# Closing projection turned round: scaled weights stationary, bias by ScalarE, transposes back to tokens

### What is the reference?

```python
# o: heads' outputs, (B, T, 16, 8); z: gate from the last experts, silu'd; x: residual
norm  = maximum(mean over (B, T) of sqrt(sum over 8 of o*o), 1e-5)      # one number per head
scale = clip(gate, 0, 1) / 16                                           # one number per head
y     = sum over heads of o[head] @ Wo[head] * scale / norm + sum over heads of scale * bo[head]
out   = x + z * y                                                       # (B, T, 128)
```

### Which lines change?

- The closing projection has the scaled weights stationary: per batch two matmuls over all 512 tokens, which give channels x tokens. ScalarE copies that out of PSUM and adds the bias column, four transposes turn it back to tokens x channels, and VectorE's product, sum and the store follow. Per batch it is matmuls of batch k+1, then transposes of batch k.
- The bias matmuls (one for each tile) are gone; the bias column is made once.
- The read of the norms, their roots, the mean and the scaling of the weights are put among the last batch's pairs (SyncE at pair 17, ScalarE at 21, VectorE at 20, 25 and 29, TensorE at 24 and 28). The roots are taken on 128 partitions x 512 in place of 16 x 4096.
- The last batch's heads' outputs, x and z are used from where they stand, with no store and load.

```diff
@@ -45,7 +45,7 @@
 CONSTS = [("ident", P), ("edge", 4 * HOR), ("count_fix", HOR), ("sel_head", 2 * P), ("sel_den", P), ("sum_group", 8)]
 MASKS = [("causal_qk", P), ("causal_kq", P)]
 PASSING = [("w_gate", 2 * C)]
-LAST = [("head_row", 2 * P), ("wop", 2 * C), ("bo", C), ("gate3", 1)]
+LAST = [("head_row", 2 * P), ("wop", 2 * C), ("bo", C), ("gate3", 1), ("sum_batch", 16)]
 
 
 def columns(parts):
...
@@ -1339,7 +1340,8 @@
                 pair_load(e, b, q)
             yield
             e.wait_ge(S["b_x"], at("b_x", b, 2))
-            e.dma_start(x_dram[b], X(b)).then_inc(S["x_saved"], 16)
+            if b < B - 1:
+                e.dma_start(x_dram[b], X(b)).then_inc(S["x_saved"], 16)
             yield
             e.wait_ge(S["split3"], at("split3", b, 1))
             stack_out(e, SPL3, 16, T, q3_dram, k3_dram, "q_out3", "k_out3")
...
@@ -1378,15 +1380,19 @@
                 if p == 10:
                     yield
                     e.wait_ge(S["nrm3"], at("nrm3", b, 3))
-                    e.dma_start(o_dram[b], OS3[:, :, :]).then_inc(S["o_saved"], 16)
+                    if b < B - 1:
+                        e.dma_start(o_dram[b], OS3[:, :, :]).then_inc(S["o_saved"], 16)
                 if p == 14:
                     yield
                     e.wait_ge(S["nrm3"], at("nrm3", b, 5))
                     for h in range(2):
                         e.dma_start(n_dram[h, :, b, :], N3[32 * h:32 * h + 8, :]).then_inc(S["n_saved"], 16)
+                if b == B - 1 and p == 17:
+                    last_norms_sp(e)
             yield
             e.wait_ge(S["b_x"], at("b_x", b, 3))
-            e.dma_start(g_dram[b], GB(b)).then_inc(S["g_saved"], 16)
+            if b < B - 1:
+                e.dma_start(g_dram[b], GB(b)).then_inc(S["g_saved"], 16)
 
         def b_pool(e, b):
             yield from b_norm_pool(e, b, 2, 80)
...
@@ -1479,6 +1485,8 @@
                 if n >= 3:
                     e.wait_ge(S["av"], at("av", b, n - 2))
                 e.activation(SL[0:m, n % 3, :], PZ(0)[0:m, :], ACT.Tanh, scale=0.5).then_inc(S["sl"], 1)
+                if b == B - 1 and l == 3 and p == 21:
+                    last_norms_act(e)
...
@@ -1648,6 +1656,8 @@
                 if p < npair(l):
                     e.wait_ge(S["gated"], at("gated", b, p + 1 + (0 if l == 2 else E2 // 2)))
                 e.tensor_tensor(AV[0:m, n % 3, :], AV[0:m, n % 3, :], SL[0:m, n % 3, :], ALU.mult).then_inc(S["av"], 1)
+                if b == B - 1 and l == 3 and p in (20, 25, 29):
+                    {20: last_gates_dve, 25: last_means_dve, 29: last_weights_dve}[p](e)
...
@@ -1833,25 +1843,25 @@
                 yield
                 if p > 0:
                     down(p - 1)
+                if b == B - 1 and l == 3 and p in (24, 28):
+                    {24: last_norms_pe, 28: last_rows_pe}[p](e)
             yield
             down(npair(l))
 
 
         DTF = DT[:, :, :].rearrange("p h t -> p (h t)")
         ln = lambda k: DTF[:, lwhere[k][0]:lwhere[k][1]]
-        WOF = DTF[:, 656:656 + 2 * C].rearrange("p (h c) -> p h c", h=2)
-        WFC = DTF[:, 912:914]
-        FC = DTF[0:16, 920:928]
-        N2 = D3[0:16, 0:B * T].rearrange("p (b t) -> p b t", b=B)
-        kept = lambda k: [U, U, U, U, D, D, UU, UU][k][:, 2048 * [0, 1, 2, 3, 0, 1, 0, 1][k]:2048 * [0, 1, 2, 3, 0, 1, 0, 1][k] + 2048]
-        O3 = lambda k: kept(k)[:, 0:1024].rearrange("p (h t) -> p h t", h=2)
-        X3 = lambda k: tiles(kept(k)[:, 1024:1536])
-        Z3 = lambda k: tiles(kept(k)[:, 1536:2048])
-
-        def final_load(e, k, signal):
-            e.dma_start(O3(k), o_dram[k]).then_inc(S[signal], 16)
-            e.dma_start(X3(k), x_dram[k]).then_inc(S[signal], 16)
-            e.dma_start(Z3(k), g_dram[k]).then_inc(S[signal], 16)
+        WOF = DTF[:, 672:672 + 2 * C].rearrange("p (h c) -> p h c", h=2)
+        WFC = DTF[:, 928:930]
+        BC = DTF[:, 930:931]
+        NS = DTF[:, 931:932]
+        FC = DTF[0:16, 936:944]
+        N2 = EP[:, 0, PAD:PAD + T]
+        YS = lambda k: PP[:, k % 2, PAD:PAD + T]
+        kept = lambda k: [U, U, U, U, D, D, UU][k][:, 2048 * [0, 1, 2, 3, 0, 1, 0][k]:2048 * [0, 1, 2, 3, 0, 1, 0][k] + 2048]
+        O3 = lambda k: kept(k)[:, 0:1024].rearrange("p (h t) -> p h t", h=2) if k < B - 1 else OS3
+        X3 = lambda k: tiles(kept(k)[:, 1024:1536]) if k < B - 1 else X(k)
+        Z3 = lambda k: tiles(kept(k)[:, 1536:2048]) if k < B - 1 else GB(k)
 
         def sp_before_final(e):
             e.wait_ge(S["mix"], at("mix", B - 1, 4))
...
@@ -1859,70 +1869,98 @@
             for s in ("o_saved", "x_saved", "g_saved"):
                 e.wait_ge(S[s], at(s, B - 1, 0))
             for k in range(B - 1):
-                final_load(e, k, "fin_in")
-
-        def sp_final(e):
-            e.wait_ge(S["b_f"], at("b_f", B - 1, 3))
+                e.dma_start(O3(k), o_dram[k]).then_inc(S["fin_in"], 16)
+                e.dma_start(X3(k), x_dram[k]).then_inc(S["fin_in"], 16)
+                e.dma_start(Z3(k), g_dram[k]).then_inc(S["fin_in"], 16)
+
+        def last_norms_sp(e):
             e.wait_ge(S["n_saved"], at("n_saved", B, 0))
-            e.dma_start(N2, n_dram.rearrange("h g b t -> (h g) b t")).then_inc(S["fin_n"], 16)
-            for s in ("o_saved", "x_saved", "g_saved"):
-                e.wait_ge(S[s], at(s, B, 0))
-            final_load(e, B - 1, "fin_in7")
-            for k in range(B):
-                e.wait_ge(S["fin_dve"], 6 + 2 * k + 2)
-                e.dma_start(out[k].rearrange("(j p) c -> p j c", p=P), Z3(k)).then_inc(S["fin_out"], 16)
-            e.wait_ge(S["fin_out"], 16 * B)
-
-        def act_final(e):
+            e.dma_start(N2, n_dram.rearrange("h g b t -> (h g b) t")).then_inc(S["fin_n"], 16)
+
+        def last_norms_act(e):
             e.wait_ge(S["fin_w"], 16)
             e.wait_ge(S["fin_n"], 16)
-            e.activation(N2, N2, ACT.Sqrt, accum_out=FC[:, 0:1]).then_inc(S["fin_sqrt"], 1)
-
-        def dve_final(e):
+            e.activation(N2, N2, ACT.Sqrt, accum_out=NS).then_inc(S["fin_sqrt"], 1)
+
+        def last_gates_dve(e):
             e.wait_ge(S["fin_w"], 16)
             g = ln("gate3")[0:16, :]
             step(e, e.tensor_scalar(FC[:, 3:4], g, 0.0, 1.0, ALU.max, ALU.min))
             e.tensor_scalar(FC[:, 4:5], FC[:, 3:4], 1.0 / NH, None, ALU.mult).then_inc(S["fin_dve"], 1)
+
+        def last_norms_pe(e):
             e.wait_ge(S["fin_dve"], 1)
             e.wait_ge(S["fin_sqrt"], 1)
-            e.tensor_scalar(FC[:, 1:2], FC[:, 0:1], 1.0 / (B * T), 1e-5, ALU.mult, ALU.max).then_inc(S["fin_dve"], 1)
-            e.wait_ge(S["fin_dve"], 2)
+            e.matmul(PS(1)[0:16, 0:1], ln("sum_batch"), NS, start=True, stop=True)
+            e.matmul(PS(2)[:, 0:1], ln("bo")[0:16, :], FC[:, 4:5], start=True, stop=True).then_inc(S["fin_mm"], 1)
+
+        def last_means_dve(e):
+            e.wait_ge(S["fin_mm"], 1)
+            e.tensor_copy(BC, PS(2)[:, 0:1]).then_inc(S["fin_dve"], 1)
+            e.tensor_scalar(FC[:, 1:2], PS(1)[0:16, 0:1], 1.0 / (B * T), 1e-5, ALU.mult, ALU.max).then_inc(S["fin_dve"], 1)
+            e.wait_ge(S["fin_dve"], 3)
             e.reciprocal(FC[:, 2:3], FC[:, 1:2]).then_inc(S["fin_dve"], 1)
-            e.wait_ge(S["fin_dve"], 3)
+            e.wait_ge(S["fin_dve"], 4)
             e.tensor_tensor(FC[:, 5:6], FC[:, 4:5], FC[:, 2:3], ALU.mult).then_inc(S["fin_dve"], 1)
-            e.wait_ge(S["fin_mm"], 1)
+
+        def last_rows_pe(e):
+            e.wait_ge(S["fin_dve"], 5)
+            for h in range(2):
+                last = e.matmul(PS(0)[:, h:h + 1], ln("head_row")[0:16, P * h:P * h + P], FC[:, 5:6], start=(h == 0), stop=(h == 1), skip_group_check=True)
+            last.then_inc(S["fin_mm"], 1)
+
+        def last_weights_dve(e):
+            e.wait_ge(S["fin_mm"], 2)
             e.tensor_copy(WFC, PS(0)[:, 0:2]).then_inc(S["fin_dve"], 1)
-            e.wait_ge(S["fin_dve"], 5)
+            e.wait_ge(S["fin_dve"], 6)
             for h in range(2):
                 last = e.tensor_scalar(WOF[:, h, :], ln("wop")[:, C * h:C * h + C], WFC[:, h:h + 1], None, ALU.mult)
             last.then_inc(S["fin_dve"], 1)
+
+        def sp_final(e):
             for k in range(B):
-                if k == 0:
-                    e.wait_ge(S["fin_in"], 48 * (B - 1))
+                e.wait_ge(S["fin_z"], 2 * k + 2)
+                e.dma_start(out[k].rearrange("(j p) c -> p j c", p=P), Z3(k)).then_inc(S["fin_out"], 16)
+            e.wait_ge(S["fin_out"], 16 * B)
+
+        def act_final(e):
+            for k in range(B):
+                e.wait_ge(S["fin_y"], k + 1)
+                if k >= 2:
+                    e.wait_ge(S["fin_t"], k - 1)
+                e.activation(YS(k), PS(k % 2), ACT.Identity, bias=BC).then_inc(S["fin_ys"], 1)
+
+        def dve_final(e):
+            for k in range(B):
                 if k == B - 1:
-                    e.wait_ge(S["fin_in7"], 48)
-                e.wait_ge(S["fin_y"], k + 1)
```

(42 more changed lines are left out.)

### What did one profiled run look like?

The page is one execution under the profiler, slowest core; times in us unless marked ns, Lnnn a source line. Parts: engine busy times, 40 slices in busy tenths (PEclk is TensorE's granted clock), DMA queues, the critical chain, the costliest instruction groups (busy, mean ns, idle before and its releaser), DMA issues.

```text
span 3851.0 us, 43741 instructions
## 1 busy us (share of the span) xinstructions
PE 3115.1 (81%) x16174; PEld 1567.3 (41%) x16174; DVE 2426.6 (63%) x4576; ACT 1662.7 (43%) x2458; POOL 596.6 (15%) x425
## 2 busy tenths in 40 slices
PE   3647868997699868997699968998699977996698
PEld 1124423553245433554245532554235532464145
DVE  4634876568756776568765776668755786634442
ACT  3504625465255634465154644446154643432231
POOL 2001000311023010321013010321013110211030
PEclk8568969998799979998699989998799988997696
DMA  3151175302842165402843047412753128412261
GB/s 112 27 95 58 46 123 139 113 14 77 145 144 68 28 106 154 124 22 60 152 133 88 20 104 121 151 39 50 136 133 102 32 81 136 137 58 65 57 203 45
DMA packets 331910, 355.91 MB, mean 92 GB/s; under 512 B 98529, under 2 KB 264225, under 8 KB 330081
## 3 DMA queue, kind: packets, MB, share of 16 engines
q1 hardware_dynamic: 331697, 353.11, 39.1%
HBM read 302.74 MB, written 49.66 MB: 92 GB/s over the span
## 4 chain that ended last, share of the span: by engine, by line
PE 52%; DVE 28%; DMA 7%; ACT 5%; issue 4%; POOL 2%; SPq 2%; ACTq 0%; DVEq 0%; POOLq 0%
DVE MX L1596 7%; PE PS L1805 6%; PE PS L1828 6%; PE PS L1832 5%; PE PS L1659 5%; PE PS L1667 5%; PE PS L1103 3%; DVE U L891 3%; PE PS L1773 3%; DVE U L898 3%; DMA UU<-k_scratch 3%; PE PS L1784 2%; DVE D L1650 2%; POOL D L1404 1%; DVE D L948 1%
## 5 line engine op out<-in xcount | busy, mean ns | idle before, releaser
L1404 POOL TENSOR_TENSOR D<-D,GW 128x512 f32<-128x512 f32 x320 | 434.7, 1359 | 1409.1 <-ACT D L1477 1173.6
L783 ACT ACTIVATE U<-U 128x2048 f32<-128x2048 f32 x256 | 488.0, 1909 | 184.3 <-DVE U L891 99.4
L1645 DVE SCALAR_TENSOR_TENSOR D<-D,PS 128x512 f32<-128x512 f32 x336 | 229.2, 682 | 399.2 <-ACT D L1481 283.6
L1477 ACT ACTIVATE D<-PS 128x512 f32<-128x512 f32 x336 | 200.2, 596 | 610.2 <-PE PS L1828 610.2
L1805 PEld LDWEIGHTS PS<-WST,D 128*128 128x128 f32 (+1 forms) x2688 | 353.0, 198 | 163.4 <-DVE D L1650 96.0
L1805 PE MATMUL PS<-WST,D 128*128 128x128 f32 (+1 forms) x2688 | 380.3, 286 | 29.3 <-DVE D L1650 29.2
L1832 PE MATMUL PS<-XT,WST 128*128 128x512 f32 (+1 forms) x672 | 372.6, 637 | 29.2 <-DVE D L1645 28.0
L898 DVE SCALAR_TENSOR_TENSOR U<-PP,RD,QB 128x512 f32<-128x512 f32 x512 | 364.1, 780 | 47.5 <-ACT QB L780 28.8
L1103 PE MATMUL PS<-U,resident 128*32 128x512 f32 x2048 | 304.6, 675 | 102.3 <-ACT U L783 102.3
L1828 PE MATMUL PS<-XT,WST 128*128 128x512 f32 (+1 forms) x672 | 369.6, 633 | 7.7 <-DMA WST<-in_pairs_dram 4.7
L1596 DVE TENSOR_REDUCE MX<-PS 128x2 f32<-128x1024 f32 x256 | 298.4, 1221 | 84.9 <-PE PS L1751 84.9
(11 more groups left out here) (345 smaller groups left out, 3907.2 us busy)
## 6 DMA issues: line engine op xcount, KB each, us to landing
GW<-gates_scratch SPq DMA_DIRECT2D x320, 256.0 KB, 4.3
WST<-in_pairs_dram SPq DMA_DIRECT2D x336, 192.0 KB, 2.4
U<-band_scratch SPq DMA_DIRECT2D x32, 1280.0 KB, 14.6
UU<-in_w_dram SPq DMA_DIRECT2D x64, 512.0 KB, 7.6
UU<-pad_scratch SPq DMA_DIRECT2D x8, 1792.0 KB
UU<-q_scratch SPq DMA_DIRECT2D x24, 384.0 KB
UU<-k_scratch SPq DMA_DIRECT2D x24, 384.0 KB
e_scratch<-D SPq DMA_DIRECT2D x8, 1024.0 KB, 4.5
```

Of the source, the lines that this page charges most:

```text
L783: e.activation(ring(i), ring(i), ACT.Gelu).then_inc(S["act"], 1)
L1404: e.tensor_tensor(AV[:, n % 3, :], AV[:, n % 3, :], GW[:, p // 2 % GWS, p % 2, :], ALU.mult).then_inc(S["gated"], 1)
```

### What were the times without the change?

| what | value |
|---|---|
| median of 3 runs | 3852.59 us |
| the profiled execution | 3852.74 us |
| its span | 3851.0 us |
| TensorE busy, share of the span | 3115.1 us, 81% |
| VectorE busy | 2426.6 us, 63% |
| ScalarE busy | 1662.7 us, 43% |
| granted TensorE clock, mean | 0.878 |
| granted TensorE clock, 3800 to 3840 us | 0.50 |
| TensorE busy, 3800 to 3840 us | 40.0 us |

### What happened to the run time?

The changed kernel has a median of 3800.84 us (4 runs, 3797.14 to 3806.8) against 3852.88 us for the kernel before (4 runs, 3845.99 to 3854.46): 52 us less. The profiled execution took 3802.5 us and its span is 3800.7 us, against 3852.74 and 3851.0.

A forecast was written before the change was run, and what follows sets the result against it. Bound by TensorE's order of work, with an idle pause, then closing batches at half clock. Span 3772.6 + 3 (norms' steps) + 20.8 (closing) + 1.4 + 2.7 (tail) = 3800.5 us; predicted 3803 us, range 3796 to 3822.

The forecast's parts named there:

- The granted clock falls in the idle time, and the eight closing batches run at half clock for 60 us: Kernel before, after the last down projection: idle 3772.6 to 3786.8 us, clock 1.00 to half, closing batches end at 3846.9.
- if TensorE never pauses for long, the clock stays at 1.00: Closing stage after the change: without a long pause, full clock, so eight batches take 20.8 us.
- 41.6 for that stage at half clock: Closing stage, if the clock falls to half all the same: 5.2 us a batch, 41.6 us for the stage.
- the forecast's account: Closing stage: the idle pause lowers the clock, and the low clock makes the eight batches take 60 us.
- It does not remove TensorE columns: Closing projection: 12 passes of 128 tokens per batch before, 8 and 4 transposes after.
- A closing batch, forecast 2.6 us, 20.8 for eight: Closing stage at clock 1.00: two 512-token matmuls of 0.86 us and four 128-token ones at 0.89 together.
- The norms' steps among the pairs, forecast 3 us: Last batch's pairs: about 1.5 us from ScalarE reach TensorE; small matmuls and VectorE's steps add about as much.
- ScalarE's stop: At pair 21: two table loads of 1.28 us and a root of about 0.6; about 1.5 us reach TensorE.
- the forecast's way to a slower kernel: Stop at pair 21 halves the clock: last 11 pairs +29 us, closing 41.6, waits over 10, end about 3861; slower: chance 0.01.
- The tail, forecast one batch of VectorE's steps, 1.4 us: After the closing matmuls: only the last batch's VectorE steps, 1.4 us, and 2.7 us to the end remain.
- Forecast span 3800.5 us: Whole kernel: 3772.6 + 3 + 20.8 + 1.4 + 2.7 = 3800.5 us, against 3851.0 before.
- The removal of the 14.2 us pause: Between last down projection and closing matmuls: idle time from 3772.6 to 3786.8 us goes; closing matmuls follow at once.

The follow-up runs named there:

- the turned forms: Kernels with scaled weights stationary: changed kernel, 3800.84 us; norms' steps behind the last pair, 3810.48; that with 8 filling matmuls, 3808.71; or with 128-column projection matmuls, 3812.68.

### Why was the prediction right in its time and wrong in its cause?

**The main cause.** The closing stage of the kernel before was long because every third matmul of it, the bias matmul, used 16 of the 128 partitions. With those matmuls left out of the kernel before and nothing else changed, it took 3810.7 us in place of 3852.0 (ratio 0.9891), and the closing stage 16.2 us in place of 60.0. With them kept but taken over 128 partitions the ratio was 0.9907 and the stage 23.1 us; with 16 partitions and another operand the ratio was 0.9994 and the stage 60.0 us. The bias matmuls cost in two ways. They held the clock at half: in the profiled run of the kernel before with its pause filled by matmuls, the same closing stage ran at 1.00 and took 33.8 us, 26 less than 60.0. And the stage is long at full clock too, 33.8 us against 16.2 without them. The change took them away by letting ScalarE add the bias as it copies; that is some 41 of the 52 us. The rest, about 10 us, is the pause: the changed kernel with the norms' steps put back behind the pairs took 3810.5 us against 3800.8 with them among the pairs (medians; the kernel before took 3853.9 and 3852.9 us beside them).

**"The granted clock falls in the idle time, and the eight closing batches run at half clock for 60 us": half right; the step that failed.** The clock did fall in the pause. That it stayed down was taken to follow from the fall, and "if TensorE never pauses for long, the clock stays at 1.00" was built on it. Three kernels contradict it. With the pause put back into the changed kernel, the clock was back at 1.00 some 4 us into the closing stage, which took 18.8 us; the forecast had 41.6 for that stage at half clock. With the old projection and no pause, the clock fell inside the stage in the profiled run, the slowest of six (3809 to 3841 us), and the stage took 58.6 us. With the pause of the kernel before filled by matmuls, the median was 3852.6 us; only four runs of ten came in near 3828. Those four, and the shortest of the six, are what the forecast's account would give: in the old form the pause can decide whether the clock falls, but it is not what keeps it down.

**"It does not remove TensorE columns": true, and misleading.** Both forms push 12 x 128 columns a batch through TensorE. What the prediction didn't weigh is that four of the 12 pieces were on 16 partitions. The trace before had two signs of it. For 60 us TensorE was busy all the time, at half clock; in each kernel here whose closing matmuls all use 128 partitions, a clock that had fallen in the pause was back within 6 us of work. And half of 60 us is 30, not the 20.8 forecast for the same columns at full clock: the sum left 9 us without a reason. They are part of what the bias matmuls cost at full clock.

**A closing batch, forecast 2.6 us, 20.8 for eight: 2.16 us and 17.0.** The two 512-column matmuls took the forecast 1.72 us. The four transposes took 0.44 us, not the 0.89 of four f32 matmuls: each transpose leaves one record of about 0.11 us in the trace where a matmul leaves two. (The note on reading the profile ahead of the prediction, that a transpose leaves two records, is wrong for that reason.)

**The norms' steps among the pairs, forecast 3 us: 2.9 us.** ScalarE's stop reached TensorE with 1.6 us (forecast 1.5), the small matmuls at pairs 24 and 28 with 1.4 (1.57 and 1.37, 2.94 together). The clock stayed at 1.00 through the stop, so the forecast's way to a slower kernel didn't begin.

**The tail, forecast one batch of VectorE's steps, 1.4 us: two batches, 2.8 us.** The eighth batch has no matmuls of a next one between its transposes and the seventh's, so both batches' transposes are done almost together, and VectorE's product and sum of the seventh (3795.25 to 3796.6) stand ahead of the eighth's (3796.58 to 3797.99).

**The sum.** Forecast span 3800.5 us, measured 3800.7. Four terms were off: +2.7 us upstream of pair 21, which is within the scatter between runs, -3.8 in the closing stage, +1.4 in the tail, and -0.1 among the pairs. They cancel, so the match to 0.2 us is luck and says nothing for the reasoning. The removal of the 14.2 us pause was forecast rightly. (That TensorE is busy without a gap until then isn't quite so: ahead of the last down projection it is idle for 0.7 us, in both kernels alike.)

The Trainium skill ("TensorE: Matmul & The Clock Gate", Part 1) says of this clock that "the default state is throttled, and activity releases the throttle". The traces agree for the closing stages whose matmuls all use 128 partitions, which came back from 0.50 to 1.00 within 3 to 6 us of their start. The trace before shows too that a stretch in which the profile counts TensorE as busy for 40.0 of 40 us can stay at 0.50.

### What carries over to other kernels?

Where TensorE is busy all the time and its clock stays at half, look at what is in the stream before blaming the pause ahead of it: matmuls on few partitions (16 here) between full ones can hold the clock down for the others too, and slow them at full clock. Here it was enough to let the engine that empties PSUM add the bias; a third matmul over 128 partitions in the bias matmul's place let the clock come back as well. And a clock theory is tested by one deletion: take the suspected matmuls out and see whether the clock comes back.

### What did the runs show of the hardware?

- A matmul on 16 partitions also slows its neighbours at equal clock. At 1.00 a tile of the old form took 0.64 us for its two matmuls on 128 partitions and 0.41 for the one on 16; with the third on 128 partitions it was 0.45 and 0.22. At 0.50 it was 1.15 and 0.72 against 0.85 and 0.43. Whether the clock is held down by the few partitions as such or by the time lost around them isn't told apart by these runs.
- With the old form and no idle pause ahead of it the outcome is not settled: with the norms' steps among the pairs the runs spread from 3809 to 3841 us, with the pause filled they split into 3825 to 3831 and 3851 to 3859. In the forms whose closing matmuls all use 128 partitions the runs lay closer: 3807 to 3815 us with the bias matmuls left out, 3833 to 3837 with them on 128 partitions, and within 10 to 20 us for each of the turned forms. The kernel before, whose traced run stays at half clock from the pause to the end, lay within 3848 to 3863 us in the 15 runs beside the filled one.
- Two table loads and a root on ScalarE, put among the pairs, held ScalarE for 3.2 us there (3743.75 to the end of the second load at 3747.55, less 0.6 us for a copy of the pair between them). The loads took 1.28 us each. The Trainium skill ("ScalarE: Activation LUTs", What ACT_TABLE_LOAD costs) has about 1283 ns for the load, which the trace confirms, and about 1380 ns more for a drain, which it does not show: the first load starts 0.02 us after the pass before it ends.
